# Grouped look-ups beside the gathers of a relational graph layer, and an earlier copy of row numbers in the sum behind it

## The diff under test

In the relation stage, the keys of five columns are copied at once, one group ahead; the five pairs of look-ups are issued between the copy of a chunk's row numbers and its gather; and what they brought is copied back once per four chunks. In the sum stage, the row numbers of the next four columns are copied between the second and the third gather of the present four, after all gathers of the previous four have landed, and each gather waits for its own buffer of the ring in place of all four of the group.

```diff
-            def gather(c, k, copies):
+            def place(c, k):
                 at = pool.value_load(chunk_pos[0:1, ds(c, 1)], min_val=0, max_val=NT * NR - 1)
                 pool.tensor_copy(stage[:, k:k + 1], node_list[:, ds(at, 1)]).then_inc(R.addr, 1)
-                pool.wait_ge(R.addr, copies)
-                pool.sem_inc(turn_taken, 1)
+
+            def gather(k):
                 pool.indirect_dma_start(out=x_ring[:, k, :], out_offset=None, in_=h_table,
                                         in_offset=bass.IndirectOffsetOnAxis(stage[:, k:k + 1], 0)).then_inc(R.got[k], 16)
...
+            def take_keys(j, n):
+                pool.tensor_copy(key_at[:, :, 0:n], keys[:, :, ds(j, n)]).then_inc(R.col_addr, 1)
+
+            def look_up(m):
                 for a, tab in enumerate((slot_table, inv_table.bitcast(I32))):
+                    pool.indirect_dma_start(out=found[:, a, m:m + 1], out_offset=None, in_=tab,
+                                            in_offset=bass.IndirectOffsetOnAxis(key_at[:, a, m:m + 1], 0))\
+                        .then_inc(R.col_got, 16)
+
+            def keep(j, n):
+                pool.tensor_copy(keys[:, :, ds(j, n)], found[:, :, 0:n]).then_inc(R.col_kept, 1)
...
                 for k in range(RING):
                     c = RING * i + k
                     ahead, near = (k + RING - 1) % RING, (k + RING - 2) % RING
-                    mine = (0, 1) if k == 0 else (k + 1,)
-                    for m in mine:
-                        look_up(PER * i + m, m % 2)
-
+                    place(c + (RING - 1), ahead)
+                    if k == 0:
+                        pool.wait_ge(R.col_addr, i + 1)
+                        pool.sem_inc(turn_taken, 1)
+                    for m in ((0, 1), (2, 3), (4,), ())[k]:
+                        look_up(m)
+
+                    pool.wait_ge(R.addr, c + RING)
+                    pool.sem_inc(turn_taken, 1)
                     pool.wait_ge(R.copied, c)
                     pool.sem_inc(turn_taken, 1)
-                    gather(c + (RING - 1), ahead, c + RING)
+                    gather(ahead)
 
                     pool.wait_ge(R.got[near], 16 * i + (16 if k < 2 else 32))
                     pool.sem_inc(R.ready, 1)
-                    for m in mine:
-                        keep(PER * i + m, m % 2, 32 * ((3, 2)[m % 2] * i + m // 2 + 1))
+                    if k == RING - 1:
+                        pool.wait_ge(R.col_got, 32 * PER * i + 32 * PER)
+                        pool.sem_inc(turn_taken, 1)
+                        keep(PER * i, PER)
+                        take_keys(PER * i + PER, PER)
...
+            def take_rows(quad, u):
+                j = pool.value_load(quad_col[0:1, ds(quad, 1)], min_val=0, max_val=ECP - QUAD)
+                pool.tensor_copy(stage[:, u * QUAD:(u + 1) * QUAD], edge_slot[:, ds(j, QUAD)]).then_inc(R.col_kept, 1)
+            take_rows(0, 0)
             with pool.Fori(0, pairs) as i:
                 for u in range(2):
-                    j = pool.value_load(quad_col[0:1, ds(2 * i + u, 1)], min_val=0, max_val=ECP - QUAD)
-                    pool.wait_ge(Q.ylow, i * LAND + (u + 1) * QUAD)
+                    pool.wait_ge(R.col_kept, kept + i * 2 + (u + 1))
                     pool.sem_inc(turn_taken, 1)
-                    pool.tensor_copy(stage[:, u * QUAD:(u + 1) * QUAD], edge_slot[:, ds(j, QUAD)]).then_inc(R.col_kept, 1)
-                    pool.wait_ge(R.col_kept, rest + i * 2 + (u + 1))
-                    pool.sem_inc(turn_taken, 1)
-                    for b in range(u * QUAD, (u + 1) * QUAD):
+                    for k in range(QUAD):
+                        b = u * QUAD + k
+                        if k == 2:
+                            pool.wait_ge(Q.yready, i * LAND + u * QUAD)
+                            take_rows(2 * i + u + 1, 1 - u)
+                        pool.wait_ge(Q.ylow, i * LAND + b + 1)
+                        pool.sem_inc(turn_taken, 1)
                         pool.indirect_dma_start(out=y_ring[:, b, :], out_offset=None, in_=messages,
                                                 in_offset=bass.IndirectOffsetOnAxis(stage[:, b:b + 1], 0)).then_inc(y_land[b], 16)
```

More of the change, by code:

```diff
@@ L97, in __init__ @@
         self.col_addr = sem("rel_col_addr")
-        self.col_got = [sem(f"rel_col_got{k}") for k in range(2)]
+        self.col_got = sem("rel_col_got")
         self.col_kept = sem("rel_col_kept")
@@ L199, in gnn_stack @@
     PER = RING + 1
-    COLS = PER * (CH // RING) + 2
+    COLS = PER * (CH // RING + 1)
     KEYS = NR * NP
@@ L238, in gnn_stack @@
         QMAX = NT * (ECP // QUAD)
-        edge_words = max(3 * ECP, ECP + QMAX)
+        edge_words = max(3 * ECP, ECP + QMAX + 2)
         table = sb("table", [P, edge_words + 2 * COLS], I32)
         edge = table[:, 0:3 * ECP].bitcast(F32).rearrange("p (a n) -> p a n", a=3)
-        quad_col = table[0:1, ECP:ECP + QMAX]
+        quad_col = table[0:1, ECP:ECP + QMAX + 2]
         keys = table[:, edge_words:edge_words + 2 * COLS].rearrange("p (a n) -> p a n", a=2)
@@ L280, in gnn_stack @@
         oh = raw_flat[:, 0:2 * ohw].bitcast(BF16).rearrange("p (u n) -> p u n", u=QUAD)
-        quad_acc, quad_step = rows[0:1, 1, 0:QMAX], rows[0:1, 3, 0:QMAX]
+        quad_acc, quad_step = rows[0:1, 1, 0:QMAX + 2], rows[0:1, 3, 0:QMAX + 2]
         node_list = rows[:, 2, 0:NT * NR].bitcast(I32)
@@ L674, in gather @@
                                         in_offset=bass.IndirectOffsetOnAxis(stage[:, k:k + 1], 0)).then_inc(R.got[k], 16)
[L676 to L680, removed]
-                pool.sem_inc(turn_taken, 1)
-                for a, tab in enumerate((slot_table, inv_table.bitcast(I32))):
-                    pool.indirect_dma_start(out=stage[:, at + 2 + a:at + 3 + a], out_offset=None, in_=tab,
-                                            in_offset=bass.IndirectOffsetOnAxis(stage[:, at + a:at + a + 1], 0))\
-                        .then_inc(R.col_got[u], 16)
@@ L687, in keep @@
[L687 to L692, removed]
+            key_at = stage[:, RING:RING + 2 * PER].rearrange("p (a n) -> p a n", a=2)
+            found = stage[:, RING + 2 * PER:RING + 4 * PER].rearrange("p (a n) -> p a n", a=2)
+            def take_keys(j, n):
+                pool.tensor_copy(key_at[:, :, 0:n], keys[:, :, ds(j, n)]).then_inc(R.col_addr, 1)
@@ new lines, in look_up @@
+            def look_up(m):
+                for a, tab in enumerate((slot_table, inv_table.bitcast(I32))):
+                    pool.indirect_dma_start(out=found[:, a, m:m + 1], out_offset=None, in_=tab,
[3 more added lines that the diff above has]
+                pool.tensor_copy(keys[:, :, ds(j, n)], found[:, :, 0:n]).then_inc(R.col_kept, 1)
+            take_keys(0, PER)
@@ L694, in _ @@
             for c in range(RING - 1):
-                gather(c, c, c + 1)
+                place(c, c)
+                pool.wait_ge(R.addr, c + 1)
+                gather(c)
             for c in range(RING - 2):
@@ L703, in _ @@
                     ahead, near = (k + RING - 1) % RING, (k + RING - 2) % RING
-                    mine = (0, 1) if k == 0 else (k + 1,)
-                    for m in mine:
-                        look_up(PER * i + m, m % 2)
+                    place(c + (RING - 1), ahead)
[6 more added lines that the diff above has]
+                    pool.sem_inc(turn_taken, 1)
                     pool.wait_ge(R.copied, c)
                     pool.sem_inc(turn_taken, 1)
-                    gather(c + (RING - 1), ahead, c + RING)
+                    gather(ahead)
                     pool.wait_ge(R.got[near], 16 * i + (16 if k < 2 else 32))
                     pool.sem_inc(R.ready, 1)
-                    for m in mine:
-                        keep(PER * i + m, m % 2, 32 * ((3, 2)[m % 2] * i + m // 2 + 1))
+                    if k == RING - 1:
[3 more added lines that the diff above has]
+                        take_keys(PER * i + PER, PER)
             more = pool.value_load(ctl_half[0:1, 2:3], min_val=1, max_val=ECP)
-            rest = PER * fours + more
             with pool.Fori(0, more) as v:
                 j = nc.s_assert_within(PER * fours + v, 0, COLS - 1, skip_runtime_bounds_check_because="the table has room for all")
-                look_up(j, 0)
-                keep(j, 0, 96 * fours + 32 * v + 32)
+                pool.wait_ge(R.col_addr, fours + v + 1)
+                pool.sem_inc(turn_taken, 1)
+                take_keys(j, 1)
+                pool.wait_ge(R.col_addr, fours + v + 2)
+                pool.sem_inc(turn_taken, 1)
+                look_up(0)
+                pool.wait_ge(R.col_got, 32 * PER * fours + 32 * v + 32)
+                pool.sem_inc(turn_taken, 1)
+                keep(j, 1)
+            kept = fours + more
             for sm, extra in ((R.got[0], 16), (R.got[1], 16), (R.got[2], 16), (R.got[3], 0)):
@@ L726, in _ @@
                 pool.sem_inc(turn_taken, 1)
-            pool.wait_ge(R.col_kept, rest)
```

(5 more changed lines are left out.)

## The computation

```python
h = jnp.maximum(_layernorm(x, axis=-1), 0.0)
seg = edge_type * n + dst
agg = jax.ops.segment_sum(h[src], seg, num_segments=N_REL * n)
cnt = jax.ops.segment_sum(ones, seg, num_segments=N_REL * n)
mean = agg.reshape(N_REL, n, -1) / jnp.maximum(cnt, 1.0).reshape(N_REL, n, 1)
h1 = jnp.einsum('rni,rio->no', mean, W_rel) + h @ W_root + b_rgcn
# then a GCN convolution of h1, and x = x + its output
```

## Where the time went without the edit

| | before |
|---|---|
| median of 3 runs | 2828.74 us (2826.45 to 2830.72) |
| the profiled execution, its own time | 2819.55 us |
| its span in the trace | 2817.9 us |
| mean granted clock of TensorE | 0.938 |
| busy: TensorE / VectorE / ScalarE / GpSimd | 84% / 55% / 38% / 37% |
| relation stage in the trace | about 625 to 1685 us |
| sum stage in the trace | about 1688 to 2035 us |

### Profiler output for the unedited kernel

One profiled execution on the slowest core, in us unless ns is written; L12 is line 12 of the kernel. 1 busy time (PEld: TensorE's weight loads), 2 busy tenths in 40 slices (PEclk: granted clock), 3 DMA queues, 4 the chain that ended last, 5 costly groups with the idle time before them and its releaser, 6 DMA issues.

```text
span 2817.9 us, 50548 instructions
## 1 busy us (share of the span) xinstructions
PE 2367.2 (84%) x12981; PEld 2203.0 (78%) x13015; DVE 1543.5 (55%) x2626; ACT 1074.6 (38%) x1833; POOL 1046.5 (37%) x1442
## 2 busy tenths in 40 slices
PE   3677668869999999999999987687797879978799
PEld 1355668869998998998998985566697879978799
DVE  6655584464433433443443436677645786687634
ACT  3222312223433433433443435555423345446421
POOL 4766000115655655655555657766400000000000
PEclk9999878989999999999999996988899989989999
DMA  6000102454555554555455447766611110011102
GB/s 215 1 0 0 52 0 94 155 202 157 182 186 169 175 202 170 170 196 182 168 193 182 172 146 235 218 212 207 200 42 60 56 39 0 12 49 53 56 12 99
DMA packets 117614, 346.41 MB, mean 123 GB/s; under 512 B 28615, under 2 KB 29595, under 8 KB 117509
## 3 DMA queue, kind: packets, MB, share of 16 engines
q1 hardware_dynamic: 73045, 205.21, 20.3%
q0 software_dynamic: 44528, 140.69, 16.2%
HBM read 258.18 MB, written 91.47 MB: 124 GB/s over the span
## 4 chain that ended last, share of the span: by engine, by line
PE 30%; issue 19%; DMA 15%; POOL 13%; DVE 11%; POOLq 5%; ACT 4%; DVEq 2%; ACTq 0%; SPq 0%
PE ps L1496 14%; DMA stage<-inv_table,stage 12%; PE ps L1553 10%; POOL stage L683 5%; PE ps L1623 4%; POOL land L747 3%; POOLq L669 3%; POOL table L692 2%; DMA land<-messages,stage 2%; POOL stage L679 2%; PE ps L1487 1%; DVE h_act L1083 1%; POOL h_act L673 1%; ACT land L831 1%; DVE agg_w L1105 1%
## 5 line engine op out<-in xcount | busy, mean ns | idle before, releaser
L1496 PE MATMUL ps<-w_a,h_t 128*128 128x384 f32 x4968 | 913.1, 340 | 5.3 <-issue 3.1
L1496 PEld LDWEIGHTS ps<-w_a,h_t 128*128 128x128 f32 x4968 | 868.0, 190 | 12.0 <-issue 8.2
L1553 PE MATMUL ps<-xw,agg_w 128*128 128x384 f32 x2800 | 539.4, 355 | 119.0 <-DVE agg_w L1105 84.3
L1553 PEld LDWEIGHTS ps<-xw,agg_w 128*128 128x128 f32 x2800 | 524.6, 201 | 131.1 <-issue 114.5
L1496 PE MATMUL ps<-xw,h_t 128*128 128x384 f32 x2448 | 457.2, 344 | 0.0
L1401 DVE TENSOR_TENSOR h_t<-ps,h_t 128x256 fp32r<-128x256 f32 x408 | 172.7, 423 | 508.1 <-ACT h_t L939 508.1
L1496 PEld LDWEIGHTS ps<-xw,h_t 128*128 128x128 f32 x2448 | 434.6, 190 | 0.0
L939 ACT ACTIVATE h_t<-ps 128x256 fp32r<-128x256 f32 x408 | 157.0, 385 | 620.2 <-PE ps L1496 431.6
L1487 PE MATMUL ps<-ident,land 128*128 128x128 f32 x1176 | 169.9, 282 | 123.7 <-DVE land L1397 67.6
L1697 PE MATMUL ps<-xw,agg_w 128*128 x736 | 203.0, 419 | 75.2 <-DVE xw L1453 73.4
L1487 PEld LDWEIGHTS ps<-ident,land 128*128 128x128 f32 x1176 | 140.0, 144 | 148.9 <-issue 128.0
(11 more groups left out here) (225 smaller groups left out, 2237.3 us busy)
## 6 DMA issues: line engine op xcount, KB each, us to landing
land<-in_L_gnn_W_rel SPq DMA_DIRECT2D x68, 1152.0 KB, 7.6
messages<-land SPq DMA_DIRECT2D x136, 384.0 KB
land<-x_state SPq DMA_DIRECT2D x40, 384.0 KB, 3.1
messages<-land POOLq DMA_DIRECT2D x34, 384.0 KB, 2.6
land<-in_L_gnn_W SPq DMA_DIRECT2D x10, 1152.0 KB, 6.4
x_state<-land SPq DMA_DIRECT2D x30, 384.0 KB, 2.3
adj<-x_state SPq DMA_DIRECT2D x10, 384.0 KB, 3.1
h_act<-x_state SPq DMA_DIRECT2D x1, 3840.0 KB, 13.1
```

The costliest lines, as they stand in the source:

```text
L1496: ins = pe.matmul(acc(h), h_t[:, a, k, :], w[:, b, k, h * HF:(h + 1) * HF], start=(k == 0 and a == 0 and b == 0), stop=(stop and k == KB - ...
L1553: ins = pe.matmul(ps[:, 2 + 2 * u + h, 0:wide], agg_w[:, a, b, :], xw[:, c, b, h * HF:h * HF + wide], start=first, stop=last, skip_group_c ...
```

## Forecast, written ahead of the run

GpSimd was taken to bound the relation stage and the sum; 2828.7 us less 64 us in the relation stage and 8 us in the sum gave 2757 us, range 2735 to 2785 us.

## On the chip

Faster: a run takes 2.6% less time than it did.

The changed kernel takes 2754.95 us as the median of four runs (2747.36 to 2760.54), the kernel before 2827.99 us (2826.45 to 2830.72): a ratio of 0.9739, with a 95% interval of 0.9709 to 0.9769. It is faster, and the forecast time of 2757 us was 2 us off. The two terms that the forecast was added up from were further off: the gain of the relation stage was 26 us too small, and the gain of the sum had the wrong sign.

A forecast was written before the change was run, and what follows sets the result against it.

The forecast's parts named there:

- the gain of the relation stage: Relation stage: GpSimd falls below TensorE's 28 us per four chunks, so the stage gets 64 us shorter.
- the gain of the sum: Sum stage: a group of four gathers goes from 7.4 to 7.2 us, a gain of 8 us.
- The limiter and the direction: Relation stage: GpSimd limits, about 30 us per four chunks, falling to 22 to 24 us; kernel faster with chance 0.94.
- the stage gains nearly TensorE's whole wait: Relation stage: of TensorE's 67.6 us wait for VectorE's copy of the gathered rows, 64 us are gained.
- the price of the wait for the previous four columns' gathers: Sum: copy waits for a landing 4.5 us after issue; two gathers cover about 4.2 us; load and copy expose about 1 us.
- what the earlier copy saves: Sum: the row-number copy's 0.82 us wait shrinks to an issue gap, giving about 24 us.
- the waits for freed buffers: Sum: GpSimd's wait for four freed buffers, 23.6 us, mostly goes.
- The landing: Sum: the previous group's fourth gather lands 4.5 us after its issue.

## Looking back

### Why the prediction was right in its sum and wrong in its parts

**The cause of the measured gain.** In the relation stage GpSimd set the pace: its program took 30.9 us for every four chunks, and TensorE's work on them takes 28.1 us. The change brought GpSimd's own work down to 20.5 us, so TensorE now sets the pace (954.5 us in place of 1040.7 us for the stage), and GpSimd waits 251.3 us for VectorE's copies where before TensorE waited 67.6 us. With only the relation stage changed the kernel took 2738.7 us, 89 us less than before; the changed sum takes back 16 to 18 us of that.

**Which part of the change carries it.** No part by itself: what counts is by how much GpSimd's work on four chunks exceeds TensorE's 28.1 us, and the changed stage leaves GpSimd 251.3 us of free time. Three parts were put back into it, one at a time. Waiting for the look-ups' data in each step, in place of once per four chunks, used up all the free time and made the stage 59 us longer (1013.7 us). Copying the keys one column at a time used up 244.5 us of it and made the stage 8 us longer (962.5 us). Copying a row number right before its gather used up some 89 us of it and cost nothing (953.5 us). So the key copies are not much cheaper for GpSimd than the waits for landings (252 and 310 us); by themselves they only just fit. The three amounts do not add up to the 352 us by which GpSimd's work fell (1050 to 698 us); how much each would gain alone in the kernel before was not tried. The forecast had listed all three as time taken out of GpSimd and had not ranked them.

Why the waits for the look-ups cost GpSimd 310 us, with 185.9 us of waiting in them: GpSimd's instructions run in the order of its program, so a wait for a transfer also holds up the next row-number load and the next look-ups behind it. With these waits in each step GpSimd stood up to 5.9 us at one of them, and its waits before the row-number copy went from 14.8 to 79.4 us. The Trainium skill says of this path on its page "DMA: Bandwidth & Descriptors", section "Anatomy of one DMA — SWDGE (gpsimd) path", that the DMA engines do not wait on semaphores: any such wait takes place on the sequencer that issues, before dispatch. The trace of the changed kernel agrees: in front of its gathers GpSimd waited for freed buffers, up to 6.8 us at a time, and issued nothing meanwhile.

**The limiter and the direction: right.** The forecast read from TensorE's one large wait, 67.6 us for the copied rows, and from GpSimd's group rows that GpSimd was the limiter, and that 22 to 24 us per four chunks would put it below TensorE. Measured were 20.5 us, without the free time.

**The gain of the relation stage: 64 us forecast, 86 us measured, and 4 us more up to the first gather of the sum**, where before GpSimd's last look-up ended 6 us after TensorE's last product of the stage. The mis-sized term is "the stage gains nearly TensorE's whole wait". The listed wait was not all that waiting cost TensorE. From one chunk's first transpose to the next, TensorE needs 6.98 us in the kernel after (949.4 us for 136 chunks). Before, the 57 chunks that ended in a wait took 7.13 us beside it, 8.5 us too much in all. The other 79 took 7.11 us, 10.1 us too much. 67.6 + 8.5 + 10.1 = 86.2 us, the whole difference. TensorE's timeline in the kernel before (start, duration; in brackets the idle time before):

```profile
1648.62 0.82 PE L1487 MATMUL ps<-ident,land 128*128 128x128 f32 x6
1649.19 6.60 PE L1496 MATMUL ps<-xw,h_t 128*128 128x384 f32 x36
1657.68 0.87 PE L1487 MATMUL ps<-ident,land 128*128 128x128 f32 x6 [1.89 <-DVE land L1397]
1658.31 8.12 PE L1496 MATMUL ps<-xw,h_t 128*128 128x384 f32 x36
1666.27 0.82 PE L1487 MATMUL ps<-ident,land 128*128 128x128 f32 x6
1666.84 6.60 PE L1496 MATMUL ps<-xw,h_t 128*128 128x384 f32 x36
```

The chunk from 1648.62 to 1657.68 takes 9.06 us, 7.17 us beside its listed wait. The next one has no wait and takes 8.59 us, since its 36 products need 8.12 us in place of 6.60 us: the granted clock over it was 0.80, after 1.00 up to the wait. Five such chunks make up 8 of the 10.1 us.

**The sum: 8 us gain forecast, 16 to 18 us loss measured.** Two terms were mis-sized: the price of the wait for the previous four columns' gathers, and what the earlier copy saves. The forecast went from 7.4 us per group: it took off 0.5 us for the copy's 0.82 us wait, shrunk to a gap between issues (24 us in all), and 0.5 us for the waits for freed buffers (23.6 us). Its 7.2 us then have room for about 0.8 us of new waiting. Its own terms are a little more: the fourth gather lands 4.5 us after its issue, two gathers at 1.5 us cover 4.2 us of that, and about 1 us of load and copy follows; with the uncovered 0.3 us counted beside that 1 us, and the copy's 0.2 us, which stood in the 7.4 us already, counted once, the group comes to 7.5 us, a loss of 3 us. The landing was right, 4.5 us in both kernels. A group in the sum of the kernel after (GpSimd's timeline, columns as in the last one; after a copy come the third and the fourth gather of one group and the first two of the next):

```profile
1922.05 0.22 POOL L757 COPY stage<-table 128x4 int32 x1 [0.98 <-SPq L568]
1922.91 0.97 POOL L770 DMA_INDIRECT land<-messages,stage  x1 [0.64 <-issue]
1924.19 0.96 POOL L770 DMA_INDIRECT land<-messages,stage  x1 [0.30 <-DVE xw L1476]
1925.45 0.95 POOL L770 DMA_INDIRECT land<-messages,stage  x1 [0.31 <-issue]
1926.71 0.96 POOL L770 DMA_INDIRECT land<-messages,stage  x1 [0.30 <-issue]
1929.54 0.18 POOL L757 COPY stage<-table 128x4 int32 x1 [1.88 <-SPq L568]
1930.40 1.21 POOL L770 DMA_INDIRECT land<-messages,stage  x1 [0.68 <-issue]
```

From the start of the fourth gather (1924.19) to the copy (1929.54) pass 5.35 us: 4.5 us until the landing, and some 0.85 us in which SyncE counts it and GpSimd loads where the next row numbers stand. The two gathers behind it end after 3.47 us here, since they take 1.26 us each from start to start when nothing holds them up, not 1.5 us; 1.88 us stay open. Over all groups the means are 5.45 us to the copy and 3.97 us to the end of the two gathers, so 1.5 us stay open, and the wait comes to 66.3 us over the sum.

On the other side, the waits for freed buffers went, as forecast: the 62 waits for VectorE that the trace still lists before gathers (20.9 us) are 0.34 us long on average, and about 0.30 us stands before every gather anyway. But the copy's own wait hardly shrank: 0.68 us still follow the copy, in place of 0.84 us, and GpSimd's idle time before gathers fell by 9.5 us (82.3 to 72.8 us), not by 24 us. With shorter issues (221.4 to 204.2 us, -17), longer copies (8.6 to 11.3 us, +3) and more idle time before the copies (23.8 to 66.8 us, +43) the balance is +19 us, and the sum grew by 17.5 us. That it was this wait, and not the single buffer waits or TensorE's lower clock in the sum (0.80, 0.84 before), shows from the copy moved behind the third gather with every wait kept: the wait fell to 2.1 us, the sum to 312.9 us and the kernel to 2703.9 us.

**So the total was right by two errors that cancel:** 26 us too little gain in front of the sum (90 measured, 64 forecast) and some 25 us in the sum itself (17.5 lost, 8 gained forecast). That the time came out 2 us off is luck.

### What to carry to other kernels

Price a part of an in-order queue by what stands behind it: a wait for a transfer's landing holds up every later issue, so collect such waits at one point as late as the data allows. Waits inside an engine's free time cost nothing until that time is used up, so a part put back alone shows only what it costs beyond it. When a copy or issue is moved ahead, find the wait that comes with it and count how much work stands in front of that wait at the speed the engine has when nothing holds it up; here one more gather in front, 1.26 us at that speed, was worth 51 us over 46 groups. And an engine's listed waits can be less than what waiting costs it (67.6 of 86.2 us here): compare the length of a full step with and without a wait.

### What the runs showed of the hardware

TensorE's granted clock sometimes fell right after a short wait. In the relation stage before, five chunks took 8.55 to 8.65 us without any wait in them, and each followed a wait of 1.89 to 2.90 us, with a granted clock of 1.00 up to the end of that wait. Two of these stretches (us; busy of each engine, granted clock, share of the DMA engines, GB/s):

```profile
800.78:809.39 8.61, 8.61 (x43) 8.56 (x44) 3.32 (x6) 1.97 (x4) 4.85 (x8) 0.80 0.85 298
1657.68:1666.27 8.59, 8.59 (x43) 8.56 (x44) 3.33 (x6) 1.97 (x4) 5.42 (x11) 0.80 0.33 91
```

A granted clock of 0.80 over the stretch means that a part of it ran at 1.2 GHz and the rest at 2.4 GHz: from 1659.7 to 1661.7 us it was 0.50. It came with the DMA engines at 0.85 and at 0.33 alike. Seven other waits of this length, such as one of 1.97 us that ended at 769.5 us, were followed by a chunk of the usual length; what tells them apart was not tried. At 1.6 us each these five chunks make 8 of the 86 us.

How long GpSimd waits for look-ups to land went with what is issued around them: with the two pairs of a step issued in a row, and the gather behind them, the waits for them came to 185.9 us with a longest of 5.9 us, against 119.8 us and 4.1 us where each pair's keys were copied in front of it.
